# Image 0's selective scan inside the deformable sampling stage, in 14 sections

## The chip, the cores and the metric

The kernel runs on one core of a Trainium2 chip. The metric is the device time of one execution in microseconds; several executions of the kernel before gave a median of 6257.39 us. The engines are TensorE (PE, its weight loads PEld), VectorE (DVE), ScalarE (ACT), GpSimd (POOL) and SyncE (SP), each with a queue of its own that runs in order; they hand work to each other through semaphores.

## What is computed

Eight images of 64 channels and 56 x 56 pixels pass four preactivated layers. Each layer normalises its input over a group and adds its result to a residual. What matters here are the last two:

```python
# layer 2, deformable 3x3 convolution: offsets and mask come from a convolution
sampled = v00*(1-wy)*(1-wx) + v01*(1-wy)*wx + v10*wy*(1-wx) + v11*wy*wx
sampled = sampled * mask[..., None]          # 9 taps, 4 gathered corners each
y = jnp.einsum('bkhwc,ock->bohw', sampled, w2)

# layer 3, selective scan over the 3136 pixels of an image, 128 rows, 16 states
def step(h, inp):
    dt_t, B_t, C_t, u_t = inp
    dA = jnp.exp(dt_t[..., None] * A)
    h = dA * h + (dt_t * u_t)[..., None] * B_t[:, None, :]
    return (h, jnp.einsum('bdn,bn->bd', h, C_t))
```

Around the scan of an image stand a layer norm, a four tap convolution, two projections, the step sizes dt (a softplus), and on the way out a gate, a projection, a second norm and a last projection. It runs twice for an image, over one channel order and the other. Images don't depend on each other in layer 3, beyond a norm over pairs of channels that the stage before must have finished.

## The kernel before

The kernel is a row of stages with a barrier of all engines between them: stage_load (normalise), stage_mix (layer 0, to 741 us), stage_flow (layers 1 and 2), stage_norm3 (factors of the last norm), stage_mamba (layer 3, from 3168 us).

stage_flow works on pairs of images: NPAIR is 4, a pair fills 128 partitions. Its unit is a tile T of 128 pixels: 24 for each image and one for the two halves left over, NSEQ = 49 for a pair and NTILE = 196 in all. Its order is written out by hand in `program`, which every engine runs with functions of its own for `tile`, `prepare` (the next image, in 24 steps) and `add_up` (joining the next pair). All preparation of image 0 runs ahead of tile 0.

- GpSimd, `gather` (L863): nine indirect DMAs for a tile, one for each tap, into `quad[T % RQ]`, RQ = 4. A row of the table holds all four corners. It waits until the buffer's last tile was scaled.
- VectorE, `tile`: `scale` (L1014) multiplies the 2304 gathered elements of a partition by the corner factors that ScalarE copied to PSUM (`cof`); `pick` (L1006) copies indices for tile T + RQ; `corners` (L1022) is one tensor_reduce of four corners to one; `add(T - 1)` (L1032) adds the projected tile before to `xres`.
- TensorE, `tile`: `project(T - 1)` (L1164, L1165), then `turn(T)` (L1155), five transposes that wait for `reduced` of T and for `added` of T - 1.
- ScalarE, `tile`: `spread_coef(T + 1)` (L1255), then copies of the turned taps (L1267, L1268).
- `prepare(q, h, s)`: s = 0 and 10 `pad`; 1 to 7 convolution chunks (`conv` L681, L683) into PSUM `cps[c % 2]`, added by `grow` (L919); 8 `measure` (L889); 11 to 14 offset chunks (`offset` L1102, L1105), copied out by ScalarE's `take_offsets` (L1210, L1212); 15 to 18 `turn_x` (L1113, copied by L1220) and `turn_offsets` (L1126); 16 and 17 `place`, `corner` (L938 to L950); 18 `weigh` (L956 to L966). SyncE then writes the table (L810), which the first gather of an image waits for.
- `add_up` at steps 19 to 22 of a pair's first image: `join` (L878) adds two SBUF tensors of 3136 elements, then the norm's measurement.

stage_mamba runs 32 periods (NCHUNK = NQ * NB, 784 pixels each), with a loop over images (`chunks`). For each of 2 x 16 states of a period TensorE copies a row of B over the partitions (L1629), VectorE multiplies (L1985) and scans (L1998), GpSimd multiplies by C (L2097), ScalarE makes the decay (L1867) and TensorE sums over states (L1642).

## Time and profile before

| | |
|---|---|
| median of 3 runs | 6257.39 us (6249.47 to 6259.31) |
| span of the profiled execution | 6244.6 us (its own time isn't listed; the median lies 12.8 us above the span) |
| VectorE, GpSimd busy | 5012.8 us, 4904.1 us |
| TensorE, ScalarE busy | 4411.3 us, 2533.4 us |
| TensorE's granted clock, mean | 0.814 |
| first and last gather of stage_flow | 885.6 us, 3119.0 us |
| first product by C of stage_mamba | 3255.3 us |

The busy time of an engine is the sum over all stages. A stage is read by itself: in a table of stretches, by what an engine waits for, and by the order of time within a tile. TensorE's clock is granted at one of two levels, 1.2 GHz (0.5) and 2.4 GHz (1.0); the mean of a stretch says how much of it was at which.

### The profile page before, as it was taken

How to read it: one execution, taken by the hardware profiler on the slowest of the kernel's cores; microseconds unless marked ns; L12 is line 12 of the kernel's file. 1: busy time of each engine (PE TensorE's matmuls, PEld its weight loads, DVE VectorE, ACT ScalarE, POOL GpSimd, SP SyncE). 2: the span in 40 equal slices, each digit the busy share in tenths (PEclk: the TensorE clock that was granted, in tenths of full speed). 3: DMA queues.
4: the chain of work that ended last, by engine and by line, in shares of the span. 5: the costliest groups of instructions: out<-in, count | busy, mean ns of one | idle time of the engine just before them, and what ended most of it. 6: DMA issues, size and time to landing. Idle time of an engine off the chain costs nothing. (4 is left out here: it accounts for less than half of the span.)

```text
span 6244.6 us, 55481 instructions
## 1 busy us (share of the span) xinstructions
PE 4411.3 (71%) x14922; PEld 2398.8 (38%) x14922; DVE 5012.8 (80%) x3958; ACT 2533.4 (41%) x3949; POOL 4904.1 (79%) x3492
## 2 busy tenths in 40 slices
PE   3777656565555657463338888888888888888887
PEld 1566523332323233232214444444444444444443
DVE  5899736776766676666639999999999999999998
ACT  2222111111111111110026666666766766766664
POOL 1777627777777777777719999999999999999997
PEclk8887766656565656655569999999999999999999
DMA  6666623444434443443324544454454544444443
GB/s 165 133 135 136 139 79 104 123 114 145 123 104 133 127 123 105 135 116 114 104 79 149 165 157 154 161 162 148 160 163 147 169 151 156 160 153 162 155 152 120
DMA packets 379240, 855.17 MB, mean 137 GB/s; under 512 B 195672, under 2 KB 238576, under 8 KB 374580
## 3 DMA queue, kind: packets, MB, share of 16 engines
q1 hardware_dynamic: 294228, 619.96, 33.3%
q0 software_dynamic: 84672, 231.32, 12.4%
q8 instruction: 135, 2.21, 0.2%
q14 instruction: 205, 1.68, 0.1%
HBM read 768.83 MB, written 56.48 MB: 132 GB/s over the span
## 5 line engine op out<-in xcount | busy, mean ns | idle before, releaser
L863 POOL DMA_INDIRECT fl_quad<-table,fl_idx x1764 | 1697.3, 962 | 695.0 <-issue 536.7
L2097 POOL TENSOR_TENSOR ma_hc<-ma_h,ma_cc 128x784 f32<-128x784 f32 x1024 | 1882.2, 1848 | 235.8 <-DVE ma_h L1998 203.7
L1642 PE MATMUL ma_bank<-ma_hc,ident 128*128 128x392 f32 x4096 | 1528.0, 495 | 10.2 <-POOL ma_hc L2097 7.6
L1998 DVE TENSOR_TENSOR_SCAN ma_h<-ma_da,ma_state,ma_bank 128x784 f32<-128x784 f32 x768 | 1418.0, 1846 | 101.6 <-DVE ma_bank L1985 3.5
L1014 DVE TENSOR_TENSOR fl_part<-fl_quad,fl_bank 128x2304 f32<-128x2304 f32 x196 | 500.1, 2552 | 710.1 <-DMA fl_quad<-table,fl_idx 696.6
L1867 ACT ACTIVATE ma_da<-ma_dt,ma_a_neg 128x784 f32<-128x784 f32 x1024 | 948.2, 943 | 271.1 <-DVE ma_h L1998 176.6
L1985 DVE TENSOR_TENSOR ma_bank<-ma_dtu,ma_bank 128x784 f32<-128x784 f32 x1024 | 983.4, 960 | 80.5 <-PE ma_bank L1629 79.1
L1155 PE MATMUL fl_bank<-ident,fl_tap 128*128 128x128 f32 (+1 forms) x980 | 242.3, 409 | 937.4 <-DVE xres L1032 876.0
L1642 PEld LDWEIGHTS ma_bank<-ma_hc,ident 128*128 128x128 f32 x4096 | 705.3, 189 | 449.5 <-POOL ma_hc L2097 36.0
L1022 DVE TENSOR_REDUCE fl_tap<-fl_part 128x576 f32<-128x2304 f32 x196 | 796.5, 4064 | 0.1
L1629 PE MATMUL ma_bank<-ma_bc,ma_sel 96*128 96x512 bf16 (+1 forms) x2048 | 514.8, 333 | 376.2 <-DVE ma_h L1998 361.0
L1155 PEld LDWEIGHTS fl_bank<-ident,fl_tap 128*128 128x128 f32 (+1 forms) x980 | 162.7, 200 | 998.7 <-DVE fl_tap L1022 997.3
L1267 ACT COPY fl_smp<-fl_bank 128x512 f32<-128x512 f32 x196 | 114.9, 586 | 1054.4 <-PE fl_bank L1155 1054.4
L1998 DVE TENSOR_TENSOR_SCAN ma_h<-ma_da,ma_zcol,ma_bank 128x784 f32<-128x784 f32 x256 | 472.8, 1847 | 37.4 <-issue 4.4
L1629 PEld LDWEIGHTS ma_bank<-ma_bc,ma_sel 96*128 96x128 bf16 x2048 | 155.2, 98 | 894.0 <-DVE ma_h L1998 645.6
L565 POOL TENSOR_TENSOR mx_prodg<-mx_win,mx_wts 128x1176 f32<-128x1176 f32 x160 | 391.2, 2488 | 24.7 <-DMA mx_win<-flat 24.5
L1164 PE MATMUL fl_bank<-fl_smp,fl_wr 128*64 128x128 f32 (+1 forms) x1600 | 330.6, 376 | 69.2 <-ACT fl_smp L1268 67.2
L469 PE MATMUL mx_tps<-mx_xt,mx_band 128*128 128x128 f32 x1456 | 341.5, 410 | 34.3 <-ACT mx_xt L507 26.6
L1255 ACT COPY fl_bank<-fl_coef 128x36 f32<-128x36 f32 x196 | 37.5, 191 | 754.2 <-DVE fl_part L1014 748.0
L469 PEld LDWEIGHTS mx_tps<-mx_xt,mx_band 128*128 128x128 f32 x1456 | 309.3, 237 | 65.8 <-ACT mx_xt L507 36.8
L1164 PEld LDWEIGHTS fl_bank<-fl_smp,fl_wr 128*64 128x64 f32 x1600 | 262.9, 196 | 174.2 <-ACT fl_smp L1268 106.1
L666 POOL TENSOR_TENSOR mx_wts<-mx_wts,mx_mask 128x1176 f32<-128x1176 f32 x28 | 74.7, 2667 | 236.6 <-DVE mx_wts L615 195.7
(229 smaller groups left out, 6131.6 us busy)
## 6 DMA issues: line engine op xcount, KB each, us to landing
ma_cc<-c_rows SPq DMA_DIRECT2D x512, 784.0 KB, 4.3
mx_win<-flat SPq DMA_DIRECT2D x64, 878.0 KB, 10.3
fl_quad<-table,fl_idx POOLq DMA_INDIRECT x1764, 2.7
table<-fl_xt SPq DMA_DIRECT2D x64, 392.0 KB
mx_mask<-in_c_mask SPq DMA_DIRECT2D x56, 294.0 KB, 4.5
ma_xs<-ma_x SPq DMA_DIRECT2D x64, 196.8 KB, 5.6
ma_xs<-ma_x SPq DMA_DIRECT2D x64, 196.5 KB, 6.1
mx_xf<-flat SPq DMA_DIRECT2D x8, 816.0 KB, 15.8
```

The lines of the kernel that those rows point to most:

```text
L469: ins = pe.matmul(ops[m], band[:, m, p, :], rhs, start=(p == 0), stop=(p == NPR - 1))
L863: gp.indirect_dma_start(quad[i][:, kk, :], None, table, bass.IndirectOffsetOnAxis(ap=idx[i][:, kk:kk + 1], axis=0))\
L1014: dve.tensor_tensor(part[e][:], quad[i][:].rearrange("p k (s c) -> p s k c", s=4), f.unsqueeze(3).to_broadcast([TS, 4, K2, CH]), ALU.mult) ...
L1022: dve.tensor_reduce(tap[e][:], part[e][:].rearrange("p s k c -> p k c s"), AX_X, ALU.add)\
L1155: ins = pe.transpose(out, tap[e][:, taps_r, :].rearrange("p k c -> p (k c)"), ident[:])
L1164: pe.matmul(out, wr2[:, r, :], smp2[e][:, r, cols], start=(r == 0), stop=False)
L1629: ins = pe.matmul(ps_bu[i % 2][:, at], sel[:, i, :], bc[g][:, at], start=True, stop=True)
L1642: ins = pe.matmul(ps_y[:, t, :], ident[:], hc[:, n % RH, at], start=False, stop=(n == DS - 1))
L1867: act.activation(da[:, i % RH, :], dt[g][:], ACT.Exp, scale=a_neg[:, i:i + 1]).then_inc(expd, 1)
L1985: dve.tensor_tensor(ps_bu[i % 2], dtu[g][:], ps_bu[i % 2], ALU.mult).then_inc(bud, 1)
L1998: dve.tensor_tensor_scan(h[:, i % RH, :], da[:, i % RH, :], ps_bu[i % 2], before, ALU.mult, ALU.add).then_inc(scand, 1)
L2097: gp.tensor_tensor(hc[:, i % RH, :], h[:, i % RH, :], cc[:, i % (NGRP * GRP), :], ALU.mult)\
```

## The change

The scan of image 0 (NLITE = 1) moves from stage_mamba into stage_flow. Its 3136 pixels are cut into 7 chunks of 448 (LC); with two channel orders that makes 14 sections (NSECT) of 16 states: 224 units (NUNIT). `units(T)` gives tile T its units, five in three tiles from tile FIRST = 59 on, so that tiles 59 to 193 have one or two each. A unit is on VectorE `times_b`, `scan`, `times_c`; on TensorE `spread_b`, `spread_c` and `gather_y`; on ScalarE `decay` and `save`. VectorE also multiplies by C here. The work of the next section and of the way out (`chain`) is laid on the units by their number n. B, C, the sum over states and all the rest have one PSUM bank each (`ps_b`, `ps_c`, `ps_y`, `ps_f`), so the sampling's own banks shrink: `cps`, `xps` and `tps` share bank 2, a chunk waits for the chunk before it to be taken, and the turning of the image comes after that of the offsets (steps 17 and 18).

In tiles with units `corners` is two additions of SBUF tensors (1152 and 576 elements in a partition); in the others it stays one tensor_reduce. RQ falls to 3, `part` to one buffer, `xres` to two pairs: pair q + 2 is loaded after pair q was stored and measured. stage_norm3 is gone; its factors are made by `normal` in the first tiles of the next pair, and for the last pair after the last tile. Loads of the scan's constants stand on SyncE ahead of the first table, `set_up` after tile 3, and 13 steps of `intro` (norm, projections and step sizes of section 0) in tiles 54 to 58. `chain` on ScalarE loads the chunks of `x3` and stores `out`. stage_mamba does images 1 to 7. The core of the diff:

```diff
+NLITE = 1
+LC = 448
+NLC = PIX // LC
...
-def stage_flow(nc, k, xres, ident):
+def stage_flow(nc, k, ident, gn3):
...
-    RQ = 4
+    RQ = 3
...
+    NSECT = 2 * NLC * NLITE
+    NUNIT = DS * NSECT
+    NCK = NLC * NLITE
+    BR = 2 * DS
+    INTRO = NSEQ + 5
+    PERSLOT = 3
+    NINTRO = 13
+    FIRST = INTRO + (NINTRO + PERSLOT - 1) // PERSLOT
+    RATE = (5, 3)
...
+        xres = s_.sb("xres", [P, 2, PIX])
...
-        part = [s_.sb(f"part{i}", [TS, 4, K2, CH]) for i in range(2)]
+        part = s_.sb("part", [TS, 4, K2, CH])
...
-        cof = bank[:, 2, 0:4 * K2]
-        psn = bank[:, 3, 0:64]
-        cps = [bank[:, 4 + i, :] for i in range(2)]
-        xps = bank[0:2 * PW, 6, 0:7 * CH].rearrange("p (a c) -> p a c", c=CH)
-        tps = bank[:, 7, 0:HT * M].rearrange("p (a m) -> p a m", m=M)
+        psn = bank[:, 1, 3 * TS:3 * TS + 64]
+        cps = bank[:, 2, :]
+        xps = bank[0:2 * PW, 2, 0:7 * CH].rearrange("p (a c) -> p a c", c=CH)
+        tps = bank[:, 2, 0:HT * M].rearrange("p (a m) -> p a m", m=M)
+        cof = bank[:, 3, 0:4 * K2]
+        ps_b, ps_c, ps_y, ps_f = (bank[:, 4 + i, 0:LC] for i in range(4))
         consts, blank, cleared, bordered, passed = (
             s_.sem(x) for x in ("consts", "blank", "cleared", "bordered", "passed"))
...
+                    T = NSEQ * q + NF * h + s
+                    tile(T)
+                    if T == 3:
+                        set_up()
                     if s < NF and b + 1 < NB:
                         prepare((b + 1) // 2, 1 - h, s)
+                    if h == 0 and 1 <= s <= 4 and q > 0:
+                        normal(q - 1, s - 1)
+                    if INTRO <= T < FIRST:
+                        for i in range(PERSLOT * (T - INTRO), min(PERSLOT * (T - INTRO + 1), NINTRO)):
+                            intro(i)
                     if h == 0 and 19 <= s < 23 and q + 1 < NPAIR:
                         add_up(q + 1, s - 19)
...
+        def units(T):
+
+            lo, hi = ((T + i - FIRST) * RATE[0] // RATE[1] for i in range(2))
+            return list(range(max(lo, 0), min(hi, NUNIT)))
...
+                if q >= 2:
+                    sp.wait_ge(stored, START + 16 * (q - 1))
+                    sp.wait_ge(moments, START + (NSTAT + 1) * (order(q - 2, 3) + 1))
+                sp.dma_start(xres[:, q % 2, :], xin[q * P:(q + 1) * P, :]).then_inc(y_in, 16)
                 sp.dma_start(y[:], y0[q * P:(q + 1) * P, :]).then_inc(y_in, 16)
...
+                if units(T):
+                    dve.tensor_tensor(part[:, 0:2], part[:, 0:2], part[:, 2:4], ALU.add).then_inc(halved, 1)
+                    dve.wait_ge(halved, START + T - FIRST + 1)
                 if T >= 2:
                     dve.wait_ge(turned, START + T - 1)
-                dve.tensor_reduce(tap[e][:], part[e][:].rearrange("p s k c -> p k c s"), AX_X, ALU.add)\
-                   .then_inc(reduced, 1)
+                if units(T):
+                    ins = dve.tensor_tensor(tap[e][:], part[:, 0], part[:, 1], ALU.add)
+                else:
+                    ins = dve.tensor_reduce(tap[e][:], part[:].rearrange("p s k c -> p k c s"), AX_X, ALU.add)
+                ins.then_inc(reduced, 1)

             def add(T):
                 q, s = T // NSEQ, T % NSEQ
...
+                own = units(T)
+                if own:
+                    times_b(own[0])
+                    scan(own[0])
                 scale(T)
+                if own:
+                    times_c(own[0])
+                    chain(own[0])
+                if own[1:]:
+                    times_b(own[1])
                 if T + RQ < NTILE:
-                    pick(T + RQ)
+                    take(T + RQ)
                 corners(T)
+                if own[1:]:
+                    scan(own[1])
                 if T:
                     add(T - 1)
-
+                if own[1:]:
+                    times_c(own[1])
...
+            def step(F):
+                g = F % 2
+                dve.wait_ge(l_lnd, START + F + 1)
+                dve.scalar_tensor_tensor(t0[:], t1[:], -1.0, t0[:], ALU.add, ALU.subtract).then_inc(l_corr, 1)
+                dve.wait_ge(l_corr, START + 2 * F + 1)
+                dve.tensor_tensor(t2[:], t2[:], t0[:], ALU.subtract).then_inc(l_corr, 1)
+                dve.wait_ge(l_corr, START + 2 * F + 2)
+                dve.tensor_tensor(ldt[g][:], ldt[g][:], t2[:], ALU.add).then_inc(l_dtd, 1)
+                dve.wait_ge(l_dtd, START + F + 1)
+                if F >= 2:
+                    dve.wait_ge(l_bud, START + DS * (F - 1))
+                dve.tensor_tensor(ldtu[g][:], ldt[g][:], lu[g][:], ALU.mult).then_inc(l_dtud, 1)
...
+            def times_b(V):
+                S = V // DS
+                dve.wait_ge(l_dtud, START + S + 1)
+                dve.wait_ge(l_bready, START + V + 1)
+                dve.tensor_tensor(ps_b, ldtu[S % 2][:], ps_b, ALU.mult).then_inc(l_bud, 1)
+
+            def scan(V):
+                S, n, X, br = place_of(V)
+                if V >= 2:
+                    dve.wait_ge(l_saved, START + V - 1)
+                    dve.wait_ge(l_hcd, START + V - 1)
+                dve.wait_ge(l_expd, START + V + 1)
+                dve.wait_ge(l_bud, START + V + 1)
+                before = lzero[:, 0:1] if X % NLC == 0 else lstate[:, br, n:n + 1]
+                dve.tensor_tensor_scan(lh[V % 2][:], lda[V % 3][:], ps_b, before, ALU.mult, ALU.add)\
+                   .then_inc(l_scand, 1)
+
+            def times_c(V):
+                if V >= 2:
+                    dve.wait_ge(l_yd, START + V - 1)
+                dve.wait_ge(l_cready, START + V + 1)
+                dve.wait_ge(l_scand, START + V + 1)
+                dve.tensor_tensor(lhc[V % 2][:], lh[V % 2][:], ps_c, ALU.mult).then_inc(l_hcd, 1)
+
...
+            def chain(V):
+                S, n, X, br = place_of(V)
+                if n == 0 and S:
+                    close(S - 1)
+                if S + 1 < NSECT:
+                    if n == 3:
+                        step(S + 1)
+                    if n == 4:
+                        left(S + 1)
+                    if n == 6:
+                        low(S + 1)
+                if br == 0 and X:
+                    if n == 9:
+                        out_scale(X - 1)
+                    if n == 11:
+                        finish(X - 1)
+                if br == 1 and X + 2 < NCK and n == 9:
+                    scale_in(X + 2)
...
                 elif r == 0:
-                    pe.wait_ge(grown, START + 7 * b + c - 1)
-                elif c < 2:
+                    pe.wait_ge(grown, START + 7 * b + c)
+                elif c == 0:
                     pe.wait_ge(grown, START + 7 * b + 7)
                 else:
...
+                if g == 0:
+                    pe.wait_ge(oread, START + 2 * b + 2)
                 pe.wait_ge(xcopied, START + 4 * b + g)
...
+            def project_u(F):
+                X, own = F // 2, slice(F % 2 * CH, (F % 2 + 1) * CH)
+                if F % 2 == 0:
+                    pe.wait_ge(l_affine, START + X + 1)
+                if F == 0:
+                    pe.wait_ge(l_logged, START + 2)
+                else:
+                    pe.wait_ge(l_left, START + F)
+                if F >= 4 and F % 2 == 0:
+                    pe.wait_ge(l_final, START + F // 2 - 1)
+                if F >= 3 and F % 2 == 1:
+                    pe.wait_ge(l_logged, START + min((F + 3) // 2, NCK))
...
+            def spread_b(V):
+                S, n = divmod(V, DS)
+                if n == 0:
+                    pe.wait_ge(l_low, START + S + 1)
+                pe.wait_ge(l_scand, START + V)
+                pe.matmul(ps_b, sel[:, n, :], lbc[S % 2][:], start=True, stop=True).then_inc(l_bready, 1)
+
+            def spread_c(V):
+                S, n = divmod(V, DS)
+                pe.wait_ge(l_hcd, START + V)
+                pe.matmul(ps_c, sel[:, DS + n, :], lbc[S % 2][:], start=True, stop=True).then_inc(l_cready, 1)
+
+            def gather_y(V):
+                S, n = divmod(V, DS)
+                if n == 0:
+                    pe.wait_ge(l_closed, START + S)
+                    pe.matmul(ps_y, skip_d[:], lu[S % 2][:], start=True, stop=False).then_inc(l_skipd, 1)
+                pe.wait_ge(l_hcd, START + V + 1)
+                pe.matmul(ps_y, ident[:], lhc[V % 2][:], start=False, stop=(n == DS - 1)).then_inc(l_yd, 1)
...
+            def after_scan(V):
+                if V + 1 < NUNIT:
+                    spread_b(V + 1)
+                chain(V)
+
+            def after_c(V):
+                gather_y(V)
+                if V + 1 < NUNIT:
+                    spread_c(V + 1)
...
+                own = units(T)
+                before = units(T - 1)
                 if T:
                     project(T - 1)
+                if before:
+                    after_c(before[-1])
+                if own:
+                    after_scan(own[0])
+                if own[1:]:
+                    after_c(own[0])
                 turn(T)
+                if own[1:]:
+                    after_scan(own[1])

...
+            def decay(V):
+                S, n = divmod(V, DS)
+                act.wait_ge(l_dtd, START + S + 1)
+                if V >= 3:
+                    act.wait_ge(l_scand, START + V - 2)
+                act.activation(lda[V % 3][:], ldt[S % 2][:], ACT.Exp, scale=a_neg[:, n:n + 1]).then_inc(l_expd, 1)
...
+                if own:
+                    unit(own[0])
                 if T + 1 < NTILE:
                     act.wait_ge(scaled, START + T + 1)
                     spread_coef(T + 1)
+                if own:
+                    chain(own[0])
+                if own[1:]:
+                    unit(own[1])
                 act.wait_ge(turned, START + T + 1)
                 if T >= 2:
                     act.wait_ge(projected, START + T - 1)
                 act.copy(smp2[e][:], ps2)
                 act.copy(smp1[e][:], ps1).then_inc(copied, 1)
+                if own[1:]:
+                    chain(own[1])

...
-    NCHUNK = NQ * NB
+    NBM = NB - NLITE
...
-            with eng.Fori(0, NB - 1) as b:
+            with eng.Fori(0, NBM - 1) as b:
...
-                piece(k["x3"][0], n)
+                piece(k["x3"][NLITE], n)
...
-        with nc.sbuf_tensor("xres", [P, NPAIR, PIX], F32) as xres:
-            stage_flow(nc, k, xres, ident)
-            stage_norm3(nc, k, xres, gn3)
+        stage_flow(nc, k, ident, gn3)
```

## Rows read from the trace of the kernel before

**Rows 1.** The page: busy time, share of the span and instructions of each engine.
```profile
PE 4411.3 (71%) x14922; PEld 2398.8 (38%) x14922; DVE 5012.8 (80%) x3958; ACT 2533.4 (41%) x3949; POOL 4904.1 (79%) x3492
```
**Rows 2.** Stretches: us, then PE, PEld, DVE, ACT, POOL busy, PEclk, DMA share, GB/s.
```profile
2000.00:2500.00 500.00, 305.33 (x1055) 170.01 (x1055) 348.42 (x265) 81.38 (x195) 379.98 (x395) 0.62 0.40 120
4000.00:5000.00 1000.00, 872.11 (x2850) 424.91 (x2849) 947.01 (x699) 686.05 (x962) 919.84 (x516) 0.99 0.48 159
...
1484.00:1528.00 44.00, 36.13 (x120) 15.31 (x121) 30.88 (x22) 4.47 (x14) 33.34 (x36) 0.87 0.36 106
1596.40:1619.00 22.60, 21.42 (x48) 8.84 (x47) 13.76 (x9) 8.34 (x18) 17.12 (x19) 0.51 0.35 105
...
3020.00:3110.00 90.00, 30.97 (x121) 21.81 (x120) 55.41 (x30) 7.46 (x24) 68.08 (x72) 0.50 0.36 105
```
**Rows 3.** One line's instructions: gathers and scalings from tile 59 on, and a wait.
```profile
L863 POOL DMA_INDIRECT fl_quad<-table,fl_idx x1223: 942/946/3152, 1572.3 to 3119.0; - x175
...
  DMA fl_quad<-table,fl_idx: 473.8, 116
```
**Rows 4.** One line's instructions: the products by C of stage_mamba.
```profile
L2097 POOL TENSOR_TENSOR ma_hc<-ma_h,ma_cc x1024: 1824/1848/1889, 3255.3 to 6223.8; 128x784 f32<-128x784 f32 x171
```
**Rows 5.** Order of time (start, length, engine, line): from stage_flow to stage_mamba.
```profile
3133.97 0.46 DVE L1037 TENSOR_TENSOR xres<-fl_bank,xres 64x64 f32<-64x64 f32 x2 [5.28 <-PE fl_bank L1165]
...
3142.07 14.84 DVE L151 BATCH_NORM_STATS2 n_stats<-xres 128x6 f32<-128x448 f32 x28 [7.64 <-PEq L106]
...
3167.90 0.17 DVE L1951 MEMSET ma_wp<- 128x128 f32 x1 [6.06 <-PEq L106]
```
**Rows 6.** Order of time: the preparation of image 0 ahead of tile 0.
```profile
806.17 0.68 DVE L919 SCALAR_TENSOR_TENSOR xres<-fl_bank,fl_cbias,xres 64x448 f32<-64x448 f32 x1 [4.12 <-PE fl_bank L683]
...
832.00 0.62 ACT L1210 ACTIVATE fl_om<-fl_bank,fl_obias 32x448 f32<-32x448 f32 x1 [1.89 <-PE fl_bank L1105]
832.63 1.06 ACT L1212 COPY fl_om<-fl_bank 32x448 f32<-32x448 f32 x2
...
859.91 0.99 PE L1113 MATMUL fl_bank<-ident,fl_xp 64*116 64x64 f32 x7
...
860.95 0.53 ACT L1220 COPY fl_xt<-fl_bank 116x448 f32<-116x448 f32 x1 [5.64 <-PE fl_bank L1113]
```
**Rows 7.** Groups by shape in stage_mamba: busy, mean ns of one, idle before.
```profile
L1998 DVE TENSOR_TENSOR_SCAN ma_h<-ma_da,ma_state,ma_bank 128x784 f32<-128x784 f32 x760 | 1403.3, 1846 | 100.7 <-DVE ma_bank L1985 3.5
L1985 DVE TENSOR_TENSOR ma_bank<-ma_dtu,ma_bank 128x784 f32<-128x784 f32 x1000 | 960.3, 960 | 13.9 <-PE ma_bank L1629 12.5
```
**Rows 8.** Order of time: a tile without preparation, near the end of stage_flow.
```profile
3099.22 2.56 DVE L1014 TENSOR_TENSOR fl_part<-fl_quad,fl_bank 128x2304 f32<-128x2304 f32 x1 [4.24 <-DMA fl_quad<-table,fl_idx]
3100.22 0.95 POOL L863 DMA_INDIRECT fl_quad<-table,fl_idx  x1 [0.30 <-issue]
...
3101.81 4.05 DVE L1022 TENSOR_REDUCE fl_tap<-fl_part 128x576 f32<-128x2304 f32 x1
...
3105.89 0.29 DVE L1032 TENSOR_TENSOR xres<-fl_bank,xres 64x128 f32<-64x128 f32 x1
...
3106.33 1.30 PE L1155 MATMUL fl_bank<-ident,fl_tap 128*128 128x128 f32 x5 [6.50 <-DVE xres L1032]
...
3107.66 0.59 ACT L1267 COPY fl_smp<-fl_bank 128x512 f32<-128x512 f32 x1 [5.67 <-PE fl_bank L1155]
...
3108.46 1.97 PE L1164 MATMUL fl_bank<-fl_smp,fl_wr 128*64 128x128 f32 x8 [0.83 <-ACT fl_smp L1268]
```
**Rows 9.** Order of time: two offset products at the low and at the high clock.
```profile
1604.54 1.75 PE L1102 MATMUL fl_bank<-fl_xp,fl_ow 128*96 128x464 f32 x2
...
1618.98 1.02 PE L1102 MATMUL fl_bank<-fl_xp,fl_ow 128*96 128x464 f32 x2
```
**Rows 10.** Order of time: an addition of two SBUF tensors, and the gather beside it.
```profile
1683.34 3.41 DVE L878 TENSOR_TENSOR xres<-xres,fl_y 128x3136 f32<-128x3136 f32 x1
...
1684.42 3.15 POOL L863 DMA_INDIRECT fl_quad<-table,fl_idx  x1 [0.30 <-issue]
```

More of the change, by code:

```diff
@@ L787, in padded_rows @@
+        for half in (lower, upper):
+            loads += [(vec[half, 3:4], "m_gamma"), (vec[half, 4:5], "m_beta"), (win[half, :], "m_win"),
+                      (vec[half, 5:6], "m_b_p"), (wp[half, half], "m_wp")]
+        NL = len(loads) + 3
+        NSET = 11
         def padded_rows(h):
@@ L1057, in _, with quiet, pair @@
             dve.wait_ge(consts, START + 16 * (NLOAD + 1))
-            program(add_up, prepare, tile)
+            program(add_up, prepare, tile, normal, set_up, intro)
             add(NTILE - 1)
+            close(NSECT - 1)
+            out_scale(NCK - 1)
+            finish(NCK - 1)
+            for s in range(4):
+                normal(NPAIR - 1, s)
+            dve.wait_ge(norm_set, START + NPAIR)
         @block.tensor
         def _(pe):
-            def pair(e):
+            def quiet(T):
+                if T >= 0:
+                    pe.wait_ge(copied, START + T + 1)
+                    pe.wait_ge(added, START + T)
+            def pair(e, T):
                 pe.wait_ge(moments, START + (NSTAT + 1) * (e + 1))
@@ L1171, in tile @@
                 turn(T)
+                if own[1:]:
+                    after_scan(own[1])
             pe.wait_ge(consts, START + 16 * (NLOAD + 1))
-            program(add_up, prepare, tile)
+            program(add_up, prepare, tile, normal, set_up, intro)
             project(NTILE - 1)
+            if units(NTILE - 1):
+                after_c(units(NTILE - 1)[-1])
+            out(NCK - 1)
+            out_average(NCK - 1)
+            out_last(NCK - 1)
+            for s in range(4):
+                normal(NPAIR - 1, s)
@@ new lines, in intro @@
+            def intro(i):
+                if i in (3, 6):
+                    affine(i // 3 - 1)
+                if i in (0, 3):
+                    keep(i // 3)
+                if i in (1, 4):
+                    root_in(i // 3)
+                if i == 6:
+                    take_u(0)
+                if i == 7:
+                    silu(0)
+                if i == 8:
+                    soft(0)
+                if i == 9:
+                    high(0)
+                if i == 11:
+                    mid(0)
+                if i == 12:
+                    for V in range(2):
+                        decay(V)
```

592 lines of the change are left out of this document (485 added, 107 removed).

## The prediction, made before the change was run

> **What bounds the kernel now.** I read three views: the page's sums and slices, the table of stretches, and the order of time in one tile. The page says that VectorE and GpSimd are each busy for four fifths of the span [rows 1]; that is an average over stages. The table of stretches separates them: in the sampling stage GpSimd is busy 380 of 500 us, VectorE 348, TensorE 305 at a clock of 0.62, while in the scan stage VectorE is busy 947 of 1000 [rows 2]. The sampling stage's GpSimd does nothing but issue gathers, each 0.95 us with 0.30 us of issue behind it, so its 76% means full. From the first gather of tile 59 to the last there are 1222 steps in 1546.7 us: 1.266 us each, 11.39 us for a tile of nine [rows 3]. VectorE waits there for gathered data 473.8 us in 116 tiles [rows 3]. So the sampling stage is bound by gathers, with some 3.5 us of VectorE free in each tile, and the scan stage by VectorE. The change moves scan work into that gap.
>
> **What is removed.** In the scan stage each image is 128 products by C. 1024 of them start between 3255.3 and 6223.8 us: 2968.5 / 1023 x 128 = 371.4 us for an image [rows 4]. One pass of a loop of equal images goes: -371. The third norm's stage goes too: the last addition of the sampling stage ends at 3134.4, the scan stage's first instruction starts at 3167.9, 33.5 us [rows 5]. In its place stand the end of image 0's last section (close, three products, two logarithm and exponent steps, finish: some 8 us), pair 3's measurement and factors (seven of the statistics at 0.53 [rows 5] and seven short hand-overs, some 8 us) and one stage change (7, where 7.6 lie between the last addition and the first statistics [rows 5]): -11 (bounds -20 and 0).
>
> **What is added at the start.** One PSUM bank in place of two for the convolutions, with the turned image in the same bank. Before the first tile nothing hides this. A convolution chunk now waits for the chunk before to be added, 0.68 us and two hand-overs of about 0.1; an offset chunk for its three ScalarE copies, 0.62 + 1.06 and the hand-overs [rows 6]: 6 x 0.85 + 6 x 1.85 = 16. The turned image, 4 x (0.99 + 0.53 + hand-overs) [rows 6], no longer lies between the offsets: +5. Sum +21 (bounds 10 and 30). The 26 loads of constants are issued by SyncE while it would wait for the table of image 0; the set-up at tile 3 and the 13 introductory steps at tiles 54 to 58 go into VectorE's 3.5 us a tile and the ring of gathered tiles: +5 (0 to 25). Three gather buffers for four cost nothing where VectorE lags less than a tile and a half (15 us), which holds in the 61 tiles without scan work.
>
> **What is added to a tile with scan work.** 224 units at 5 in 3 tiles from tile 59 take tiles 59 to 193: 135 tiles.
>
> VectorE's own work. Sizes by a line through 784 elements at 0.960 and 2304 at 2.552 us, 1.047 ns an element [rows 7, 8]: 448 elements 0.61, 1152 elements 1.35, 576 elements 0.74. The trace has scans of one size only, 784 in 1.846 [rows 7]; for 448, proportional gives 1.06 and the other slope 1.49; I take 1.15, near the lower end, as the other instructions' fixed part is 0.15 us. A unit is product by B, scan, product by C: 2.37, and 5/3 of it 3.95. A tile: scaling 2.55, two additions 2.09 for the reduction's 4.05, index copy and addition 0.40, units 3.95; a section (9.6 tiles) has about 9 further instructions, 5.3 us, 0.55 a tile. Sum 9.5. The preparation of the next image, now: 348.4 / 500 x 11.39 = 7.9 us busy a tile, less 7.06 for the tile's own four [rows 2, 8], 0.9, and 0.1 for the norm moved in: 10.5 us. That alone would stay under 11.39.
>
> VectorE's waits. Turning a tile waits for the addition of the tile before; in tiles of two units that addition now stands behind the second scan, 1.4 us later. Behind the turn in TensorE's queue are the copy of B for the next unit, preparation, the projection (which waits for ScalarE's copies), the sum over states and the copy of C. VectorE's next product by B, scaling's neighbours and product by C wait for these, since B and C have one bank each. I walked three tiles (2, 2 and 1 units) with the trace's durations: turn 1.3, ScalarE 0.85, projection 2.6 at the low clock [rows 8]; an f32 product of 448 columns about 0.9 at the low and 0.5 at the high clock, from 1.75 and 1.02 for two of 464 [rows 9]. At the low clock the three tiles take 32.8 us, 10.9 each, where the same work is 9.0; at the high clock 9.6. With the section's steps, the preparation, and its own new waits (the offsets' second chunk behind ScalarE's copies in four tiles of an image, turns in four, convolutions in seven: 22 us an image at the high clock, 35 to 60 at the low, 0.9 to 2.4 a tile) VectorE's pace is 12.0 at the high clock (9.6 + 0.55 + 1.0 + 0.9) and 14.5 or more at the low.
>
> GpSimd's side. During the 3.41 us addition of two SBUF operands, a gather started 1.08 us in took 3.15 us and ended 0.82 after the addition, where the others take 0.95 [rows 10]. A gather that starts inside such an addition waits for its end. The new first addition is two SBUF operands for 1.35 us, longer than a gather's step, so it delays one gather by 0.1 to 1.35, on average 0.7; the second addition falls in the released gather's step. With 0.1 for the section's steps: 11.39 + 0.8 = 12.2 a tile. Scaling, products and scans have one operand in PSUM, and beside the scaling gathers keep 0.95 [rows 8].
>
> By the Trainium skill's page "SBUF — State Buffer", section "Who interferes with whom", an addition of two SBUF operands takes only the read side of the port that VectorE and GpSimd share, and a probe showed no stalled DMA from it, the writing of descriptors needing the write side (the page calls that inferred). By that rule no gather would wait and GpSimd's side would stay 11.39; by the row it is 12.2. The trace disagrees with the rule.
>
> The clock. Quiet tiles now run at 0.50, the tiles of the convolutions at 0.87, two tiles of offsets nearly full at 0.51 [rows 2]. Scan work adds 3.2 us a tile (low clock) in places where TensorE idled. I take two thirds of the time at the high clock: 12.0 + 2.5 / 3 = 12.8, and 12.9 with GpSimd's delays where VectorE is ahead. Cost: (12.9 - 11.39) x 135 = +204 (bounds 12.1: +96; 14.5: +420).
>
> **The sum.** 6244.6 - 371 - 11 + 21 + 5 + 204 = 6093 as a span. The profiled execution's own time isn't listed; the median of the runs is 12.8 above the span. So 6105.
>
> **The rivals.**
> (a) High clock throughout. TensorE's gaps get short, VectorE's pace falls to 12.0 and GpSimd's 12.2 rules: 6105 - 0.7 x 135 = 6010. For it: the clock of 0.87 where products are dense. Against: 0.51 in dense offset tiles.
> (b) No gather delayed by additions, the rule cited above: VectorE's 12.8 alone, 6092 at the mixed clock. Against it the row of 3.15 us. The page is that named before.
> (c) The ring of three runs dry or full: measuring, corners, weights and joining the next pair are 4 to 9 us extra in single tiles, on a VectorE that no longer recovers 3.5 us a tile. Paces add where they took turns: 13.5, 6186. For it: both sides are within 0.7 us.
> (d) Slower. TensorE stays low in all but the convolution tiles, where quiet tiles now are, and its in-order queue, with one bank each for B and C, sets the pace: 14.5, 6105 + 216 = 6321. It turns the sign from 14.0 a tile: (6257 - 6105) / 135 = 1.13 above 12.9. For it: 0.50 in the quiet tiles, 0.51 beside the offsets. Against: in the quiet tile TensorE idles 6.5 us before the turn [rows 8], and scan products fall just there.
> That the work isn't done where it says can't be: scan loop and addresses start at image 1.
>
> **How the numbers follow.** Forecast 12.5 to 13.2 a tile (6050 to 6145): 0.45. (a) 0.20, (b) 0.07, (c) 0.15, (d) 0.13. The range leaves out most of (d) and takes in (a) with its bounds (12.1, and 10 less at the start) and (c) with the scan's dearer bound: 5985 to 6265. Within 0.2% of before (12 us, about what a measurement of this kernel can tell from no change): 0.02. Slower by more: 0.12. Faster: 0.86.
>
> **What would show it.** Gathers from tile 59 to 193 at 12.9 us a nine; their median still 0.95, with one in nine lengthened beside the additions; VectorE busy about 10.5 of each 12.9, its idle time put down to TensorE's copies of B and C and, less, to gathers; the two additions 1.35 and 0.74, the scan 1.15, products 0.61; a clock near 0.8 there; first gather 21 us later than 885.6; scan stage shorter by 371. The prediction fails if the clock in quiet scan tiles is 0.5, if the 448-element scan is near 1.5, or if gathers wait for VectorE's scaling in most tiles at over 14 us.

## The result, and the profile after

The changed kernel takes 6296.96 us in the median (6292.05 to 6302.32), the kernel before beside it 6254.74 us: a ratio of 1.0068, 95% interval 1.0054 to 1.0082. It is 42 us slower, where 6105 was forecast, 150 us faster, with a range up to 6265. The profiled execution has a span of 6300.5 us, 55.9 more than before.

The page of the changed kernel: span, busy time of the engines, the clock by slice (the middle third is the sampling stage).

```profile
span 6300.5 us, 56610 instructions
...
PE 4721.9 (75%) x15116; PEld 2456.9 (39%) x15116; DVE 4967.0 (79%) x4643; ACT 2610.0 (41%) x4324; POOL 4670.0 (74%) x3300
...
PEclk8788766556666676767766589999999999999999
```

VectorE and GpSimd are both less busy than before [rows 1] in a longer span, TensorE is busier. The added time VectorE and GpSimd spend waiting.

One line's instructions: the gathers of the sampling stage, and what GpSimd waited for ahead of them; then the products by C in the scan stage.

```profile
L1002 POOL DMA_INDIRECT fl_quad<-table,fl_idx x1764: 943/949/4017, 914.7 to 3558.1; - x196
...
  issue: 496.0, 1627
  DVE fl_idx L1156: 325.5, 77
```
```profile
L2742 POOL TENSOR_TENSOR ma_hc<-ma_h,ma_cc x896: 1828/1850/1907, 3686.0 to 6280.4; 128x784 f32<-128x784 f32 x180
```

The first gather is 29.1 us later than before (914.7, where it was 885.6). Tile 59's first gather starts at 1590.2 and tile 194's at 3536.6, 14.42 us a tile where it was 11.39 [rows 3]: +409. The scan stage has 1/8 less: 2594.4 / 895 x 128 = 371 us for an image, as before [rows 4], and from its first instruction to the end it is 376 us shorter. From the last gather to that first instruction it is 41.8 us (3558.1 to 3600.0), where it was 48.9: -7. The sum is 29 + 1 (tiles 0 to 58) + 409 - 7 - 376 = +56.

Gathers run up to three tiles ahead of VectorE, so this sum puts a cost of tiles 54 to 58 on the tiles behind them. Counted by VectorE's scalings, tile 59 begins at 1632.5, where it was 1572.5, and tile 194 at 3549.6, where it was 3110.4. That is 29 (start) + 31 (tiles 0 to 58) + 379 (tiles 59 to 193, 14.20 us each) - 7 - 376 = +56. Tile 54 is scaled 30.2 us later than before and tile 59 60.0: the five tiles with the introduction cost 30 us. VectorE's view of one of them:

```profile
1565.38 0.63 DVE L1243 TENSOR_TENSOR fl_l<-fl_l,fl_lt 128x448 f32<-128x448 f32 x1 [11.26 <-ACT fl_lt L1770]
```

The stretch of tiles 59 to 193 in the changed kernel, from the gathers' side: us, then PE, PEld, DVE, ACT, POOL busy, PEclk, DMA share, GB/s. Under it who waited for whom there: total us, times, longest.

```profile
1590.20:3524.90 1934.70, 1429.06 (x4154) 693.29 (x4154) 1358.83 (x1713) 545.24 (x1263) 1265.02 (x1206) 0.68 0.32 94
```
```profile
DVE fl_lhc L1309 <- PE fl_bank L1577: 472.6, 108, 12.6
DVE fl_bank L1291 <- PE fl_bank L1572: 54.3, 60, 1.3
```

VectorE works 1358.8 / 135 = 10.1 us a tile, near the 10.5 of the forecast. It idles 4.3 us more, and 3.5 of them (472.6 / 135) stand ahead of one instruction, the product by C (L1309), which waits for TensorE's copy of C into PSUM (L1577). The order of time in one tile shows why.

```profile
3178.70 0.58 PE L1572 MATMUL fl_bank<-fl_lbc,fl_sel 96*128 96x448 bf16 x1
...
3179.08 5.59 PE L1434 MATMUL fl_bank<-fl_fold,fl_om 96*128 96x27 f32 x26
...
3181.22 2.53 DVE L1164 TENSOR_TENSOR fl_part<-fl_quad,fl_bank 128x2304 f32<-128x2304 f32 x1
...
3184.59 1.97 PE L1489 MATMUL fl_bank<-fl_smp,fl_wr 128*64 128x128 f32 x8
...
3186.49 0.69 PE L1490 MATMUL fl_bank<-fl_smp,fl_wr 64*64 64x128 f32 x2
...
3187.11 1.86 PE L1585 MATMUL fl_bank<-fl_lhc,ident 128*128 128x448 f32 x2
3188.76 0.58 PE L1577 MATMUL fl_bank<-fl_lbc,fl_sel 96*128 96x448 bf16 x1
...
3189.44 0.62 DVE L1309 TENSOR_TENSOR fl_lhc<-fl_lh,fl_bank 128x448 f32<-128x448 f32 x1 [5.69 <-PE fl_bank L1577]
```

TensorE's queue holds, in this order: the copy of B, the offsets' turn of the next image (5.6 us), the projection (2.6), the sum over states (1.9), the copy of C. VectorE finished scaling at 3183.8 and stood 5.7 us. Behind it stood its own index copy, and GpSimd, which waited for that copy: 325.5 us in all.

### The profile page after: what moved, and what is told of

Same layout as the page of the kernel before. It is cut to its first block and busy times, and to the rows that moved or that the text cites. A ratio compares the mean times of both kernels' runs of the same rounds, so it can differ in the third digit from the quotient of the medians.

```text
span 6300.5 us, 56610 instructions
## 1 busy us (share of the span) xinstructions
PE 4721.9 (75%) x15116; PEld 2456.9 (39%) x15116; DVE 4967.0 (79%) x4643; ACT 2610.0 (41%) x4324; POOL 4670.0 (74%) x3300
## 5 line engine op out<-in xcount | busy, mean ns | idle before, releaser
L1002 POOL DMA_INDIRECT fl_quad<-table,fl_idx x1764 | 1805.0, 1023 | 1023.6 <-issue 496.0
L2742 POOL TENSOR_TENSOR ma_hc<-ma_h,ma_cc 128x784 f32<-128x784 f32 x896 | 1647.9, 1850 | 205.4 <-DVE ma_h L2643 177.6
L2287 PE MATMUL ma_bank<-ma_hc,ident 128*128 128x392 f32 x3584 | 1335.0, 494 | 9.4 <-POOL ma_hc L2742 7.0
L2643 DVE TENSOR_TENSOR_SCAN ma_h<-ma_da,ma_state,ma_bank 128x784 f32<-128x784 f32 x672 | 1241.0, 1847 | 87.0
L2512 ACT ACTIVATE ma_da<-ma_dt,ma_a_neg 128x784 f32<-128x784 f32 x896 | 829.8, 943 | 240.6 <-DVE ma_h L2643 158.7
L2630 DVE TENSOR_TENSOR ma_bank<-ma_dtu,ma_bank 128x784 f32<-128x784 f32 x896 | 860.5, 960 | 75.9 <-PE ma_bank L2274 75.0
L2287 PEld LDWEIGHTS ma_bank<-ma_hc,ident 128*128 128x128 f32 x3584 | 616.4, 189 | 393.3 <-POOL ma_hc L2742 32.3
L2274 PE MATMUL ma_bank<-ma_bc,ma_sel 96*128 96x512 bf16 (+1 forms) x1792 | 450.5, 333 | 329.6 <-DVE ma_h L2643 314.5
L1309 DVE TENSOR_TENSOR fl_lhc<-fl_lh,fl_bank 128x448 f32<-128x448 f32 x224 | 138.9, 620 | 476.8 <-PE fl_bank L1577 474.8
L1585 PE MATMUL fl_bank<-fl_lhc,ident 128*128 128x448 f32 x448 | 322.6, 814 | 41.8 <-DVE fl_lhc L1309 41.6
```

The costliest lines, as they stand in the source:

```text
L1002: gp.indirect_dma_start(quad[i][:, kk, :], None, table, bass.IndirectOffsetOnAxis(ap=idx[i][:, kk:kk + 1], axis=0))\
L2274: ins = pe.matmul(ps_bu[i % 2][:, at], sel[:, i, :], bc[g][:, at], start=True, stop=True)
L2287: ins = pe.matmul(ps_y[:, t, :], ident[:], hc[:, n % RH, at], start=False, stop=(n == DS - 1))
L2512: act.activation(da[:, i % RH, :], dt[g][:], ACT.Exp, scale=a_neg[:, i:i + 1]).then_inc(expd, 1)
L2630: dve.tensor_tensor(ps_bu[i % 2], dtu[g][:], ps_bu[i % 2], ALU.mult).then_inc(bud, 1)
L2643: dve.tensor_tensor_scan(h[:, i % RH, :], da[:, i % RH, :], ps_bu[i % 2], before, ALU.mult, ALU.add).then_inc(scand, 1)
```

## The experiments

All edits but one are in the changed kernel. They ran in three jobs, each beside the kernel before, whose median was 6248.3, 6258.4 and 6248.4 us; the result above stands beside 6254.7. A gain over the changed kernel below is a difference of medians of two jobs. By the ratios to the kernel before most of them are 4 to 10 us smaller, and less than some 15 us isn't resolved. Theory Q is that the copy of C stands too late in TensorE's queue; the rivals are TensorE's load and low clock (L), late gathers (G) and the additions' hold on the gathers (P).

**Order of TensorE's queue alone.**

```diff
...
-                if before:
-                    after_c(before[-1])
                 if own:
                     after_scan(own[0])
-                if own[1:]:
                     after_c(own[0])
                 turn(T)
                 if own[1:]:
-                    after_scan(own[1])
+                    if own[1] + 1 < NUNIT:
+                        spread_b(own[1] + 1)
+                    after_c(own[1])
+                    chain(own[1])
...
```

> Edit: TensorE makes the sum over states and the copy of C for the next unit (after_c) in the tile of the unit itself, ahead of the next image's preparation and of the projection, and no longer behind them. The work is the same. Theory Q (queue order): in the changed kernel VectorE's product by C waited 472.6 us in 108 places for TensorE's copy of C, which stands behind sum, projection and preparation in TensorE's queue; that is what makes 14.4 us a tile. Without it VectorE needs 10.1 us of work and some 1.5 of other waits, and GpSimd 12.2: a pace of 12.2 to 12.8, so 6297 - 1.9 x 135 = 6040 us (6000 to 6090). Rival L (TensorE's load at the low clock): TensorE is busy 1429 of 1935 us there, and the same work in another order gives at most 0.4 us a tile: 6245 or more. Rival G (gathers start late because their indices are copied behind the waiting product by C): most of the gain comes too, but early_take brings as much.

Measured 6060.01 us, ratio 0.9697 (0.9681 to 0.9713): 237 us faster than the changed kernel, 3% faster than the one before, for the same instructions. The stretch with scan work:

```profile
1590.20:3200.00 1609.80, 1212.84 (x4024) 605.47 (x4024) 1298.48 (x1650) 529.49 (x1224) 1186.07 (x1145) 0.76 0.37 108
```
```profile
DVE fl_bank L1291 <- PE fl_bank L1572: 199.5, 99, 10.8
DVE fl_xres L1188 <- PE fl_bank L1490: 38.2, 15, 11.0
DVE fl_lhc L1309 <- PE fl_bank L1577: 17.8, 6, 5.8
```

The waits for C fall from 472.6 to 17.8 us; 199.5 us of waits for B appear, where there were 54.3. The pace is 12.60 us a tile, inside the 12.2 to 12.8 expected. The clock rose too, from 0.69 in the same window of the changed kernel to 0.76, and this run doesn't separate its part. The run with unread products below gives a price, 120 us for 0.12: an estimate of some 70 us for 0.07. So the order of the queue was the larger cause.

**Index copy ahead of the waiting product.** `take(T + RQ)` moved directly behind `scale(T)`.

> Edit: VectorE copies the indices for the tile three ahead directly behind the scaling, and no longer behind the product by C and the second product by B. GpSimd waited 325.5 us for that copy. Theory Q: GpSimd's wait is slack that the stalled VectorE gives it; gathers start earlier and wait for scaling in its place, pace unchanged: within 25 us of 6297. Rival G: the gathers are late for VectorE, which then waits for them: 100 us or more faster (6200 or less).

Measured 6277.04 us (ratio 1.0052, 1.0035 to 1.0068), 20 us below the changed kernel by medians and 10 by ratios, whose intervals overlap: no gain is shown. GpSimd's wait for the index copy stayed, 311.4 us where it was 325.5: the copy itself is behind a scaling that comes late. Theory G, which wanted 100 us, falls. The wait of GpSimd followed from VectorE's.

**One tensor_reduce in all tiles.** The branch with the two additions taken out.

> Edit: one tensor_reduce of the corners in all tiles, no additions of two SBUF tensors there. Theory Q: VectorE's path from the product by C to the turn gets 4.07 - 2.11 = 1.96 us longer in 133 tiles, and the turn starts later by as much: 6297 + 260 = 6557 (6480 to 6570). Rival P (the additions delay gathers by 0.8 us a tile and that rules): the time falls or stays, 6190 to 6300, with all gathers at 0.95 us.

Measured 6566.56 us (1.0510, 1.0492 to 1.0527): +270, as expected. The pace rises by 1.88 us to 16.30, and VectorE's own durations say 1.96 (4.07 against 1.35 + 0.76). The tile is a cycle through VectorE and TensorE, and what VectorE adds between product by C and turn is paid nearly in full, though the gathers are back at 0.96 us. P falls as the cause of the 14.4.

**Half of the sums left out.** Odd states only count the semaphore up.

```diff
                 pe.wait_ge(l_hcd, START + V + 1)
-                pe.matmul(ps_y, ident[:], lhc[V % 2][:], start=False, stop=(n == DS - 1)).then_inc(l_yd, 1)
+                if n % 2:
+                    pe.sem_inc(l_yd, 1)
+                else:
+                    pe.matmul(ps_y, ident[:], lhc[V % 2][:], start=False, stop=(n == DS - 2)).then_inc(l_yd, 1)
```

> Edit: TensorE leaves out the sum over states for the odd states of image 0 (112 of 224 products of 448 f32 columns, each two records of 0.81 us, 1.6 us); that part of the computation is missing. Theory Q: this work stands ahead of the copy of C; 0.83 of them a tile gives up to 1.35 us a tile: 6297 - 135 = 6160 (6115 to 6230). Rival L says much the same, but early_c then shows little; a rival in which VectorE's own work or the gathers rule gives no change (6280 or more).

Measured 6251.74 us (1.0008, 0.9999 to 1.0018): 45 us faster than the changed kernel, a third of what I expected and outside my bounds. I had counted every sum as ahead of VectorE's wait; in the queue's order only the one behind a tile's last unit is. Half of those would still be 67 x 1.6 = 108 us. The stretch's clock fell with the work (0.66 in 1590 to 3200 us, where it was 0.69); how much of the rest that explains is open.

**Part of the convolutions left out.** The chunks of images 3 to 7 do two of six products.

```diff
...
+    if not full:
+        pe.matmul(out, w2[:, 1, :], v[:, c * CROWS:(c + 1) * CROWS, 1:1 + WW], start=True, stop=False)
+        return pe.matmul(out, w1[:, 1, :], v[0:CH, c * CROWS + 2:(c + 1) * CROWS + 2, 1:1 + WW],
+                         start=False, stop=True)
...
-                ins = conv_products(pe, cps[h * CH:(h + 1) * CH, 0:CCOL], cw2, cw1, xp, c)
+                ins = conv_products(pe, cps[h * CH:(h + 1) * CH, 0:CCOL], cw2, cw1, xp, c, full=(2 * q + h < 3))
```

> Edit in the changed kernel: the convolution chunks of images 3 to 7 do two of their six products on TensorE; the other four are left out, so that part of the computation is missing. 28 of these chunks lie in tiles with scan work, each some 6.3 us of TensorE in the changed kernel, 4.2 of it left out. Theory Q (they stand ahead of the copy of C in the queue): the tiles of steps 1 to 8, now 12 to 17 us, come down to some 12.5, 6297 - 28 x 3 = 6210 us (6170 to 6240). Rival (VectorE's own work or gathers rule there): 6280 or more, as in the kernel before, where the same tiles take 11.2 us whatever TensorE does.

Measured 6242.28 us (0.9986, 0.9976 to 0.9995), 55 us faster, over 28 chunks 2.0 us each where 3 was expected: outside my bounds (6170 to 6240) by 2 us. VectorE's waits for C fell to 418.8 us. The work in the queue counts, but less than its length. Over the seven tiles behind the chunks of an image the clock was 0.80 to 0.83 and is 0.66 to 0.70 here, so what remains takes longer. Load alone isn't the cause: two experiments that took work away gained 45 and 55 us, the one that moved it 237.

**Unread products ahead of the turn.** In tiles with units, where TensorE waits for VectorE.

```diff
+                if units(T):
+                    pe.wait_ge(copied, START + T)
+                    for i in range(6):
+                        pe.matmul(bank[:, 0, :], sel[:, 0, :], sel[:, 0:4, :].rearrange("p n m -> p (n m)"),
+                                  start=True, stop=True)
                 pe.wait_ge(reduced, START + T + 1)
```

> Edit in the changed kernel: six products of 512 bf16 columns that nobody reads, ahead of each turn in the tiles with scan work, where TensorE waits some 3 us for VectorE. The clock of that stretch was 0.68. Rival L (the low clock makes the pace): the clock rises above 0.85, everything else in the queue is shorter, 60 to 150 us faster. Theory Q alone: the products fill idle time and cost nothing or a little, the clock gives little, as what counts is where the copy of C stands: 6270 to 6330.

```profile
1590.20:3400.00 1809.80, 1433.02 (x4952) 678.81 (x4952) 1353.76 (x1710) 545.71 (x1262) 1248.27 (x1199) 0.80 0.34 101
```

Measured 6177.37 us (0.9883, 0.9866 to 0.9899): 120 us faster with more work. Theory Q alone is refuted by this, since it allowed 6270 at best; rival L holds beside it, though the clock reached 0.80 and not above the 0.85 expected. At 0.80 in place of 0.68 each item ahead of the copy of C is shorter, 13.56 us a tile. The waits for C are still 361.8 us.

**Further along the queue.** On top of the first edit: both moves together; the preparation moved to the middle of the following tile; that with the index copy. On top of both moves: the copy of B ahead of the projection.

> Edit: early_c and early_take together. In early_c VectorE waits 199.5 us for the copy of B and GpSimd 86 us for the index copy. If VectorE rules there too, the index copy is slack again: 6060 within 25. If the gathers rule in part (VectorE waited 13 us for gathered data): 20 to 60 us faster than early_c.

Measured 6056.75 us (0.9684, 0.9667 to 0.9700): the same as with TensorE's move alone.

> Edit on top of early_c: TensorE (steps 1 to 7 and 11 to 18) and ScalarE (11 to 18) do the preparation of the next image in the middle of the following tile, just ahead of the turn, where TensorE waited 359 us for VectorE in the changed kernel. Theory Q: the copy of B for a tile's second unit stood behind preparation and projection (199.5 us of waits in early_c); those waits go, up to a pace of 11.8 to 12.2, that of the tiles without preparation: 6060 - 0.6 x 135 = 5980 us (5950 to 6030). Rival: the turn comes later in the tiles with offsets, as TensorE waits there for ScalarE, and nothing is gained: 6060 or slower.

```diff
...
                 if own:
                     after_scan(own[0])
                     after_c(own[0])
+                while pending:
+                    prepare(*pending.pop(0))
                 turn(T)
...
```

Measured 6063.77 us (0.9683, 0.9667 to 0.9699), no gain, where I had expected 5980. The wait changed its place: VectorE now waits for convolution chunks that it adds (L1060), and less for B. Stretch 1590 to 3250 us:

```profile
DVE fl_bank L1291 <- PE fl_bank L1572: 132.2, 78, 7.7
DVE fl_xres L1060 <- PE fl_bank L688: 102.4, 29, 6.7
```

> Edit: late and early_take together. With VectorE's waits gone GpSimd is the next bound, and an index copy behind the product by C begins to matter: 10 to 40 us faster than late. If VectorE still rules, the same as late within 10.

Measured 6077.13 us (0.9708, 0.9692 to 0.9724): no gain either; the 13 us above the run before it aren't resolved, as the intervals overlap.

> Edit on top of early_both: TensorE copies B for the tile's second unit ahead of the projection of the tile before, and no longer behind it. In early_both VectorE waited 200 us in 102 places for this copy. The projection takes 1.5 us at the high clock and 2.6 at the low; where the wait is only that, it goes: 60 x 1.5 = 90 us of the waits, and with the addition behind it some of it comes back: 6000 (5970 to 6045). Rival (the preparation before it is what makes the wait): 6040 or more.

```diff
...
+                if own and own[0] + 1 < NUNIT:
+                    spread_b(own[0] + 1)
                 if T:
                     project(T - 1)
                 if own:
-                    after_scan(own[0])
+                    chain(own[0])
                     after_c(own[0])
...
```

Measured 5993.96 us (0.9591, 0.9575 to 0.9607), 63 us below both moves together (58 by ratios) from one instruction's place. The pace is 12.18, where it was 12.55; waits for B fell from 200 to 120.3 us.

> Edit: b_first and the six unused products of warm. If the low clock is what is left of VectorE's waits: the clock above 0.9 in the stretch and 20 to 60 us faster than b_first. If the products delay the turn: 0 to 30 us slower than b_first.

Measured 5986.88 us (0.9586, 0.9570 to 0.9602), the fastest of all, 4.1% below the kernel before; 7 us from the run before it, which the two intervals don't separate. Its clock in the stretch is 0.85. Once the queue is in order the clock brings little. The likely reason is that GpSimd is then full: from 1590.2 to 3220 us, 1629.8 us, it issues gathers for 1242.4 and stands 364.0 behind them, 99% of the stretch; in the run before it 98%. No run made the gathers shorter to test it.

```profile
L1002 POOL DMA_INDIRECT fl_quad<-table,fl_idx x1215 | 1242.4, 1023 | 387.4 <-issue 364.0 <-DVE fl_idx L1156 20.4 <-DVE fl_part L1164 3.0
```

**The price of the additions for the gathers.** In the kernel before, where the gathers rule, the corners by two additions in all tiles.

```diff
+                dve.tensor_tensor(part[e][:, 0:2], part[e][:, 0:2], part[e][:, 2:4], ALU.add).then_inc(halved, 1)
+                dve.wait_ge(halved, START + T + 1)
...
-                dve.tensor_reduce(tap[e][:], part[e][:].rearrange("p s k c -> p k c s"), AX_X, ALU.add)\
-                   .then_inc(reduced, 1)
+                dve.tensor_tensor(tap[e][:], part[e][:, 0], part[e][:, 1], ALU.add).then_inc(reduced, 1)
```

> Edit in the kernel before: the corners by two additions of SBUF tensors (1152 and 576 elements) in all 196 tiles, no scan work in them; nothing else. It measures the price of the additions for the gathers where the gathers rule. Port theory (my 0.7 us a tile on average, bounds 0.1 and 1.35, from the gather of 3.15 us beside an addition of 3.41): 6248 + 0.7 x 196 = 6385 us (6270 to 6510), one gather a tile of up to 2.2 us. Page rule (Trainium skill, SBUF — State Buffer, Who interferes with whom: such an addition takes only the read side and did not stall a DMA): within 10 us of 6248, less up to 5 at the stage's end.

Measured 6316.39 us (1.0098, 1.0081 to 1.0114): +58, with 2 us less of VectorE's work a tile. That is 0.30 us a tile (0.34 by the gathers' pace, 11.73 for 11.39), near the lower end of 0.1 to 1.35. The order of time shows one gather beside the first addition:

```profile
3020.04 1.36 DVE L1021 TENSOR_TENSOR fl_part<-fl_part 128x1152 f32<-128x1152 f32 x1
3020.98 1.23 POOL L864 DMA_INDIRECT fl_quad<-table,fl_idx  x1 [0.30 <-issue]
3021.43 0.76 DVE L1025 TENSOR_TENSOR fl_tap<-fl_part 128x576 f32<-128x576 f32 x1
```

The addition ends at 3021.40 and the gather at 3022.21, 0.81 us later, as beside the long addition before [rows 10]. It is short because the two engines keep step in this kernel: scaling follows the landing of a tile's gathers, so the addition meets the following gather at nearly the same place, here 0.94 us in, and in most tiles between 0.8 and 1.0. In the changed kernel they don't keep this step. Its gathers take 1049 ns on average where they took 961, 0.79 us more a tile, close to the 0.7 of the forecast. One reason shows in the order of time: GpSimd, released by the index copy, starts its gather just inside the addition that follows the copy.

```profile
3163.16 1.35 DVE L1171 TENSOR_TENSOR fl_part<-fl_part 128x1152 f32<-128x1152 f32 x1
3163.53 1.81 POOL L1002 DMA_INDIRECT fl_quad<-table,fl_idx  x1 [6.08 <-DVE fl_idx L1156]
```

The Trainium skill's statement (SBUF — State Buffer, "Who interferes with whom") that such an addition didn't stall a DMA in a probe, with a reason that it calls inferred, disagrees with these rows and with the 58 us. The same section says that an instruction with two SBUF inputs contends with a GpSimd instruction that reads SBUF. The gather has its indices in SBUF, so that sentence would agree; no run separates the two.

## Why the prediction was wrong

The step that failed is the price of VectorE's waits, in the tiles with scan work and, with a smaller sum, in those with the introduction.

- **What bounds the kernel, and what is removed**: right. 371 us for an image, measured 371; the whole scan stage 376 shorter. The removed norm stage gave 7 of the 11. (The forecast's 1546.7 us begin at 1572.3, with a gather of tile 60 and not of tile 59, whose first is at 1559.8. The 11.39 doesn't change.)
- **The start**: +21 forecast, +29.1 measured, inside its bounds. An offset chunk takes 5.44 us where it was 3.58, a convolution chunk 5.64 where it was 4.80, both as forecast (1.86 and 0.84). What I left out is that the stage's memsets are 7.1 us later (the last at 755.9 where it was 748.8). Of these, 2.9 come from the stage before, whose last reduction starts at 730.6 where it started at 727.7, and 1.3 from three new memsets. The other 3.0 are a longer gap between the stages (16.2 for 13.2 us). The stage has 60 semaphores more, which its start raises one by one; that this makes the gap isn't shown. In the kernels with the same start the first gather falls between 908.7 and 918.0 us, so single microseconds mean little here.
- **Set-up, introduction, three buffers**: +5 forecast (0 to 25), +31 measured by the scalings, of them +1 up to tile 54. The introduction's steps were to go into VectorE's 3.5 us a tile, but VectorE stood 11.3 and 12.3 us for ScalarE (L1770) and 11.1 us for a projection. At 1554 us a convolution chunk of 6.6 us stands in TensorE's queue ahead of the introduction's two products, which ScalarE's input hangs on: the same fault as in the tiles behind it.
- **VectorE's own work**: 10.5 us forecast, 10.1 measured; scan 1.144, product 0.620 to 0.624, additions 1.351 and 0.758, where 1.15, 0.61, 1.35 and 0.74 stood.
- **VectorE's waits**: this term failed. 12.9 us a tile were forecast with 2.4 of waits; 14.4 came by the gathers and 14.2 by the scalings, with 4.3 and 4.2 of waits, 3.5 of them for the copy of C. Two inputs of the walk were wrong. First the f32 product of 448 columns. I read [rows 9], 1.75 us for x2, as two products. It is one: the program issues one and the trace holds two records. The sum over states shows it, 440 records for 221 units, 812 ns each, so 1.62 us on average, 1.86 at the low and 1.02 at the high clock, where I had walked with 0.9 and 0.5. It enters the walk once a tile ahead of the copy of C, and in every step of `chain`. (The row stands below.) Second the clock: I took two thirds of the time at the high level, a mean of 0.83; measured 0.68, a bit over a third. By the forecast's own two paces that alone gives 12.0 + 0.64 x 2.5 = 13.6; the run with unread products shows the clock's share, 120 us for 0.12. The rest up to 14.2 I put down to the product's length, by working only; taking half of the sums away gave 45 us, less than the walk says, so how the rest is shared stays open. What the runs do show is that the waits hang on the order: the same products in another order left 17.8 us of waits for C.
- **GpSimd's side**: forecast as nearly as tight (12.2). In the changed kernel it never ruled. Its delays there are 0.79 us a tile (0.8 forecast), and in the last two reordered kernels, where it is full, it takes 1.03 + 0.30 us a gather, 12.0 a tile.
- **Rivals (b) and (c)**: gathers were delayed, against (b). Against (c), the ring never ran dry: VectorE has no wait for gathered data in the stretch. It did run full, and GpSimd waited 325.5 us, but copying the indices earlier showed that this follows from VectorE's stall.
- **Rival (d)**, given 0.13, is what happened in kind: TensorE's ordered queue with one bank each for B and C sets the pace, 14.4 where 14.5 was given. Its sum said 6321, measured 6297. Its condition, a clock that stays low, came only in part (0.68), so that its number is this near is partly luck. My argument against it was that scan products fill TensorE's gaps before the turn. They do so in part: TensorE waited 359.0 us there (below), where the kernel before had 619.3 in the same tiles. But the copy of C stands behind preparation and projection in the program's order, and the filled gap doesn't bring it forward.
- **Rival (a)**, a high clock throughout, is reached by no run; with the queue in order and the clock at 0.85 the pace is 12.07, close to its 12.2.

Groups by shape and waits of TensorE in the changed kernel, tiles 59 to 193:

```profile
L1585 PE MATMUL fl_bank<-fl_lhc,ident 128*128 128x448 f32 x440 | 316.0, 812 | 41.5 <-DVE fl_lhc L1309 41.2
```
```profile
PE fl_bank L1480 <- DVE fl_xres L1188: 359.0, 127, 7.6
```

TensorE and VectorE each waited for the other: TensorE 359 us ahead of the turn (which stands behind VectorE's second scan), VectorE 473 us ahead of the product by C. Two engines at 74% and 70% with such a pair of waits are bound by the cycle between them, and by neither engine. I had the cycle in the forecast, walked it for tiles without preparation, where it costs little (the last 23 tiles, without a next image, take 11.5 us on average by the scalings), and put a lump of 0.9 to 2.4 us on it for the preparation. The tiles behind the offset chunks took some 18 us.

## What to carry to other kernels

When work is put into an engine's idle time, its place in every other engine's ordered queue decides what it costs: name for each small instruction that another engine waits for all that stands ahead of it, preparation of later work too, and put the small one first. Here the same instructions in three orders took 6297, 6060 and 5994 us. The 30 us of the introduction are the same lesson. Before counting a duration from the trace, divide the records by the number of instructions in the program. A collision of two engines has a fixed phase only where they run in step (0.3 us a tile in the kernel before); an average over phases (0.7) came near the 0.79 where they don't. And when one wait is gone, ask which engine is full next: here GpSimd, at 12.0 us a tile.

## What the runs showed of the hardware

- More work made the kernel faster. 810 products that nobody reads raised the granted clock from 0.68 to 0.80 and took 120 us off. In the kernel with its queue in order they raised it from 0.76 to 0.85 and gave 7 us, within the uncertainty, with GpSimd full in both.
- Taking work off TensorE lowered its clock and returned less than the work: the tiles behind convolution chunks went from a clock of 0.80 to 0.83 to one of 0.66 to 0.70 with two thirds of the chunks' products gone.
- An addition of two SBUF operands on VectorE holds up a gather's issue on GpSimd until its end plus 0.81 us (0.82 beside the long one [rows 10]); the scaling with one operand in PSUM doesn't (0.95 us beside it [rows 8], as elsewhere).
- One f32 product of 448 columns stands as two records in the trace (440 records for 221 instructions) and takes 1.86 us at the low and 1.02 at the high clock.
